# Loads and clearing for the causal attention moved into the normalization ahead of it

### What does this kernel compute?

```python
h = tok(x)
h = h + relative_attention(layernorm(h))
h = h + ffn_block(layernorm(h))      # the change acts here
h = h + wide_attention(layernorm(h))
h = h + moe(layernorm(h))

def ffn_block(x):                    # x: tokens x 64
    n = rmsnorm(x, ln1_w)            # the two norms are done in one pass
    q, k, v = n @ wq.T, n @ wk.T, n @ wv.T      # 4 query heads, 2 key heads of 16
    q, k = q*cos + rotate_half(q)*sin, k*cos + rotate_half(k)*sin
    y = softmax(causal(q @ k.T / 4)) @ v
    x = x + y @ wo.T
    return x + experts(rmsnorm(x, ln2_w))
```

### Which lines change?

A new object holds the three weight tiles and two semaphores. The normalization's block now issues the five loads behind its own load of the norm's weights, clears the five operand tiles and fills the value tile's fixed columns on GpSimd. The ones in the key tiles are written at the head of the constants' block by GpSimd, where VectorE wrote them. All tiles concerned are allocated ahead of the normalization. What each step computes is unchanged.

```diff
-def normalize_twice(m, src, dst, eps, eps_again, gamma=None, beta=None, once=None):
+def normalize_twice(m, src, dst, eps, eps_again, gamma=None, beta=None, once=None, early=None):
...
                 sp.dma_start(affine[:, k * D:(k + 1) * D], v.partition_broadcast(P)).then_inc(loaded, 16)
+            if early:
+                early.load(sp)
+
+        @block.gpsimd
+        def _(pool):
+            if early:
+                early.clear(pool)
...
+class CausalEarly:
+    def __init__(self, m, a, QS, KS, Vall, C, mask, c):
+        self.m, self.a, self.cleared_tiles, self.Vall = m, a, QS + KS, Vall
...
+        self.loads = ((self.wqk, "causal_qk"), (self.wv, "causal_v"), (self.rope, "rope_table"), (C, "causal_out"), (mask, "causal_mask"))
...
+    def load(self, sp):
+        for tile, name in self.loads:
+            sp.dma_start(tile[:], self.a[name]).then_inc(self.loaded, 16)
+
+    def clear(self, pool):
+        nc, V = self.m.nc, self.Vall[:].rearrange("p (b k t w) -> p b k t w", b=B, k=2, t=TPB)
+        for t in self.cleared_tiles:
+            nc.gpsimd.memset(t[:].bitcast(F32), 0.0).then_inc(self.zeroed, 1)
+        nc.gpsimd.memset(V[:, :, :, :, 16:17], 1.0)
+        nc.gpsimd.memset(V[:, :, :, :, 17:32], 0.0)
...
 def causal_constants(...):
         @block.sync
         def _(sp):
-            for tile, name in ((wqk, "causal_qk"), (wv, "causal_v"), (rope, "rope_table"), (C, "causal_out"), (mask, "causal_mask")):
-                sp.dma_start(tile[:], a[name]).then_inc(loaded, 16)
             sp.wait_ge(cleared, 2 * len(KS))
...
         @block.gpsimd
         def _(pool):
-            for t in QS + KS:
-                nc.gpsimd.memset(t[:].bitcast(F32), 0.0).then_inc(zeroed, 1)
+            pool.wait_ge(early.zeroed, len(QS + KS))
+            for n, t in enumerate(KS):
+                for half in (0, D):
+                    nc.gpsimd.memset(t[half:half + 1, :].bitcast(F32), 1.0).then_inc(cleared, 1)
+            pool.wait_ge(cleared, 2 * len(KS))
...
         @block.vector
         def _(dve):
-            nc.vector.memset(V[:, :, :, :, 16:17], 1.0)
-            nc.vector.memset(V[:, :, :, :, 17:32], 0.0)
-            dve.wait_ge(zeroed, len(QS + KS))
-            for t in KS:
-                for half in (0, D):
-                    nc.vector.memset(t[half:half + 1, :].bitcast(F32), 1.0).then_inc(cleared, 1)
             dve.wait_ge(loaded, 80)
```

More of the change, by code:

```diff
@@ L685, with causal_constants @@
     projected, load, constants, bounced = False, None, (), None
-def causal_constants(m, a, Y, R, Vall, QS, KS, C, mask, q_in, k_in):
+class CausalEarly:
+    def __init__(self, m, a, QS, KS, Vall, C, mask, c):
+        self.m, self.a, self.cleared_tiles, self.Vall = m, a, QS + KS, Vall
+        self.wqk, self.wv = m.sbuf("early_wqk1", [D, 2 * 96], F32, c), m.sbuf("early_wv1", [D, 32], F32, c)
+        self.rope = m.sbuf("early_rope", [96, 2 * S], F32, c)
+        self.loads = ((self.wqk, "causal_qk"), (self.wv, "causal_v"), (self.rope, "rope_table"), (C, "causal_out"), (mask, "causal_mask"))
+        self.loaded, self.zeroed = m.sem("early_loaded1"), m.sem("early_zeroed1")
+    def load(self, sp):
[7 more added lines that the diff above has]
+        nc.gpsimd.memset(V[:, :, :, :, 17:32], 0.0)
+def causal_constants(m, early, Y, R, Vall, QS, KS, q_in, k_in):
     nc, tag = m.nc, m.stage("cconst")
@@ L694, in causal_constants @@
     with ExitStack() as c:
-        wqk, wv = m.sbuf(tag + "_wqk", [D, 2 * QK], F32, c), m.sbuf(tag + "_wv", [D, 32], F32, c)
-        rope = m.sbuf(tag + "_rope", [QK, 2 * S], F32, c)
+        wqk, wv, rope, loaded = early.wqk, early.wv, early.rope, early.loaded
         XT = [m.sbuf(f"{tag}_XT{k}", [D, BANK], F32, c) for k in range(2)]
         products = [m.sbuf(f"{tag}_products{k}", [QK, 2 * BANK], F32, c) for k in range(2)]
-        loaded, turned, copied, made, valued, multiplied, kept_v, summed, rounded_s, split, cleared, zeroed = (
-            m.sem(tag + n) for n in ("_loaded _turned _copied _made _valued _multiplied _kept_v _summed _rounded _split "
-                                     "_cleared _zeroed").split())
+        turned, copied, made, valued, multiplied, kept_v, summed, rounded_s, split, cleared = (
+            m.sem(tag + n) for n in ("_turned _copied _made _valued _multiplied _kept_v _summed _rounded _split _cleared").split())
         block = c.enter_context(nc.Block())
@@ L1904, in tower @@
         m.renew_semaphores()
-        normalize_twice(m, m.H, Y, LN_EPS, RMS_EPS, gamma=a["ln1_w"], once=X)
         with ExitStack() as c:
@@ L1914, in tower @@
             q_in, k_in = ([m.sem(f"{n}_in{k}") for k in range(3)] for n in ("causal_Q", "causal_K"))
-            causal_constants(m, a, Y, R, Vall, QS, KS, C, mask, q_in, k_in)
+            with ExitStack() as before:
+                early = CausalEarly(m, a, QS, KS, Vall, C, mask, before)
+                normalize_twice(m, m.H, Y, LN_EPS, RMS_EPS, gamma=a["ln1_w"], once=X, early=early)
+                causal_constants(m, early, Y, R, Vall, QS, KS, q_in, k_in)
             probs = [m.sbuf(f"causal_probs{k}", [P, BANK], F32, c)[:] for k in range(8)]
```

### What does the profiler show before the change?

How to read it: one execution, slowest core, us unless ns; L and a number is a source line. 1 busy time by engine, 2 the same in 40 slices (tenths; PEclk the granted TensorE clock), 3 DMA queues, 4 the chain that set the end, 5 groups by cost and what they waited for, 6 DMA issues and landing times. The chain is left out here.

```text
span 2874.5 us, 44444 instructions
## 1 busy us (share of the span) xinstructions
PE 2462.8 (86%) x16536; PEld 1420.4 (49%) x16536; DVE 1803.0 (63%) x3657; ACT 1305.1 (45%) x2521; POOL 464.2 (16%) x1186
## 2 busy tenths in 40 slices
PE   5488888888885888866867999999999999999667
PEld 4356666665663444434434555555555554555343
DVE  6555555555554688847765666666666666666444
ACT  2134444444443166643332555555555555555434
POOL 3423333333333122220000000000000000000000
PEclk9589999999997599977986999999999999999879
DMA  3713113330201322100000000000000000000000
GB/s 133 169 29 53 26 29 53 53 52 4 51 1 29 55 34 35 12 27 1 1 4 6 2 2 2 2 2 2 2 2 2 2 2 2 2 2 2 2 19 14
DMA packets 38132, 66.25 MB, mean 23 GB/s; under 512 B 24817, under 2 KB 26177, under 8 KB 32897
## 3 DMA queue, kind: packets, MB, share of 16 engines
q1 hardware_dynamic: 37922, 63.41, 11.4%
HBM read 30.68 MB, written 10.49 MB: 14 GB/s over the span
## 5 line engine op out<-in xcount | busy, mean ns | idle before, releaser
L1356 DVE TENSOR_REDUCE wide_part<-psum 128x1 f32<-128x512 f32 x1024 | 655.9, 682 | 156.5 <-PE psum L1339 150.9
L569 ACT ACTIVATE wide_probs<-psum 128x512 f32<-128x512 f32 x1024 | 528.8, 603 | 375.2 <-PE psum L1351 373.5
L536 PE MATMUL psum<-wide_probs,X 128*64 128x512 f32 x2048 | 495.7, 605 | 0.0
L1183 DVE TENSOR_REDUCE relative_part<-psum 128x1 f32<-128x512 f32 x360 | 233.1, 687 | 120.2 <-PE psum L1155 62.5
L1339 PE MATMUL psum<-XH,wide_QH 64*128 64x512 f32 x1024 | 241.4, 464 | 29.4 <-DVE wide_part L1356 28.7
L536 PEld LDWEIGHTS psum<-wide_probs,X 128*64 128x64 f32 x2048 | 124.3, 136 | 231.9 <-issue 148.7
L676 POOL TENSOR_TENSOR H<-H,wide_scaled 128x256 f32<-128x256 f32 x64 | 47.4, 741 | 1156.6 <-DVE wide_scaled L617 1156.6
L1346 PE MATMUL psum<-wide_QH,XH 64*128 64x512 f32 x512 | 201.5, 394 | 0.0
L1350 PE MATMUL psum<-wide_QH,XL 64*128 64x512 f32 x512 | 201.3, 393 | 0.0
L1351 PE MATMUL psum<-wide_QH,XL 64*128 64x512 f32 x512 | 201.1, 393 | 0.0
L1347 PE MATMUL psum<-wide_QH,XH 64*128 64x512 f32 x512 | 201.0, 393 | 0.0
(11 more groups left out here) (347 smaller groups left out, 5020.9 us busy)
## 6 DMA issues: line engine op xcount, KB each, us to landing
rel_L<-turned SPq DMA_DIRECT2D x32, 512.0 KB, 11.9
turned<-rel_L SPq DMA_DIRECT2D x32, 256.0 KB, 2.6
rel_Q<-rel_R SPq DMA_DIRECT2D x48, 128.0 KB, 5.8
rel_K<-rel_R SPq DMA_DIRECT2D x48, 128.0 KB, 6.2
causal_Q<-turned SPq DMA_DIRECT2D x42, 128.0 KB, 5.3
causal_K<-turned SPq DMA_DIRECT2D x18, 128.0 KB, 5.9
rel_R<-tokens_dram SPq DMA_DIRECT2D x4, 512.0 KB, 5.5
early_turn<-rel_turn_dram SPq DMA_DIRECT2D x1, 2048.0 KB, 9.5
```

Of the source, the lines that this page charges most:

```text
L536: last = nc.tensor.matmul(m.bank(O_BANK)[g * W:(g + 1) * W, seen:], ops.values_of(i.g, i.y * GROUP + r), probs[(i.cycle * GROUP + r) % AHE ...
L569: nc.scalar.activation(probs[n % AHEAD][:, seen:], m.bank(S0 + n % SBANKS)[:, seen:], ACT.Exp).then_inc(exp_done, 1)
L1183: return nc.vector.tensor_reduce(out, bank, axis=AX.X, op=ALU.max)
L1356: ops.maximum = lambda i, r, bank, out: nc.vector.tensor_reduce(out, bank, axis=AX.X, op=ALU.max)
```

### How long did it take before?

| What | Value |
|---|---|
| measured time, median of three | 2877.41 us (2877.25 to 2880.54) |
| the profiled execution's own time | 2876.19 us |
| its span | 2874.5 us |
| TensorE busy in the span | 2462.8 us (86%) |
| normalization, 896.0 to 912.6 us | VectorE busy 14.89, GpSimd 0.00, DMA share 0.01 |
| head of the constants, 912.6 to 924.5 us | TensorE busy 0.00, VectorE 2.73, GpSimd 8.79, DMA share 0.72 |
| rest of the constants, 924.5 to 976.9 us | TensorE busy 49.52 |
| granted clock of TensorE | 0.50 from 924.5 to 976.9 and from 1000 to 1004, 1.00 from 1006 to 1010 |

### Did it help?

About level: a run takes 0.40% less time than it did.

The kernel went from a median of 2876.07 us to 2865.53 us over twelve runs of each; the ratio is 0.9960, with a 95% interval of 0.9951 to 0.9969. The executions of one kernel spread over some 10 us (2859.14 to 2871.57 us with the change), as much as the gain itself. So the experiments are read from the stage concerned inside their traces: from the start of the normalization's first reduction to the first matmul of the causal scores. Each kernel was traced once, but like parts agree from trace to trace: from the first reduction to the next block it takes 16.15 us wherever no clearing holds the normalization up (three traces), and from TensorE's start to the first scores 52.84 to 52.87 us in five of the six.

What follows compares the result with a forecast made beforehand. TensorE's start, idle until the last of five loads, was taken to set the stage's end. Terms: -11.3 us for that wait, +1.2 us for the held scalar operation, sum -10.1 us, giving 2867.3 us, range 2862.5 to 2872.0 us.

Steps and rivals of the forecast that it cites:

- Removing the wait for the loads gives 11.3 us.: Start of the constants' block: loads issued about 16 us earlier let TensorE start at 913.2 instead of 924.52, removing 11.3 us.
- The rows of ones that VectorE writes into the key tiles end just as the first products are ready at 930.78, and cost next to nothing today.: Constants' block before the change: VectorE's ones finish just as first products are ready at 930.78, costing next to nothing.
- Writing the ones on GpSimd adds about nothing.: Constants' block: four rows on GpSimd take 7.4 us; its first addition, 7.6 us behind TensorE's start, is due then anyway.
- The scalar operation of the normalization loses 1.2 us to a clearing under way.: Normalization, line 234: its one tiny scalar operation, held to the end of a GpSimd clearing, loses about 1.2 us.
- The strongest way to no gain: GpSimd's clearing holds all of VectorE's normalization for 10 us and the later clock rise takes the rest: 2878 us.
- The clock's rise may stay put.: Clock rise near 1005 us: if it moves with the work, the whole gain stays; if not, some is lost.

### Why was the prediction right?

The prediction was 2867.3 us with a range of 2862.5 to 2872.0 us; measured were 2865.53 us, and 10.5 us less than before (8.9 to 14.1 us by the 95% interval) where 10.1 us had been forecast.

The main cause: between the normalization and the first transposition TensorE stood idle for 11.53 us, waiting for constants that were requested only there. With loads and clearing ahead of that point the wait is 0.04 us, and the stage, from the normalization's first reduction to the first matmul of the causal scores, fell from 80.55 to 70.07 us. It takes both moves. With the loads alone moved the stage took 76.41 us, with the clearing alone 81.89 us; the separate effects, -4.14 and +1.34 us, add up to -2.8 us, not to the -10.48 us of both together.

In the kernel before, VectorE's last row of ones ends at 930.75 us, right ahead of its first product at 930.78:

```profile
928.99 1.76 DVE L770 MEMSET causal_K<- 1x2048 f32 x1 [0.48 <-issue]
```

Point by point:

- *Removing the wait for the loads gives 11.3 us.* It gave 11.49 us: TensorE started 0.04 us into the block where 0.2 us had been allowed. But the prediction put this whole term down to the loads, on the ground that TensorE's start sets the stage's end. With the loads alone moved TensorE started just as early, and the stage's end came only 4.14 us earlier; the rest opens only when the clearing is out of the way too.
- *The rows of ones that VectorE writes into the key tiles end just as the first products are ready at 930.78, and cost next to nothing today.* At 930.78 VectorE starts the first product; it was ready earlier. After the change, where VectorE does wait for TensorE, the first product starts 5.65 us behind TensorE's start, and by that, as an estimate, it was ready at about 930.2 before. So the clearing with its ones was a second wait, which ended some 0.6 us behind the first. That cost the stage nothing, as the prediction says (52.87 us from TensorE's start to the first scores, 52.84 after the change), but when the loads alone came early it became the wait that counts, and TensorE stood still for 7.31 us ahead of its third chunk. The sum came out because the change moved the clearing as well, for which the prediction had counted a cost and no gain: that part was luck.
- *Writing the ones on GpSimd adds about nothing.* So it was: the four rows took 7.35 us and ended 0.38 us behind the products that GpSimd's first addition needs, and the stage was not longer for it. With the ones back on VectorE the stage took the same 70.07 us, since two chunks in flight absorb a first product that starts later.
- *The scalar operation of the normalization loses 1.2 us to a clearing under way.* It lost 1.04 us: 1.22 us instead of 0.18, and it ended at 905.37 us, right behind GpSimd's second clearing, which ended at 905.34. With the clearing told to start only behind it, it took 0.18 us and the stage 69.03 us; with the loads alone moved it took 0.18 us too. The Trainium skill, "SBUF — State Buffer", section "Who interferes with whom", says that VectorE's tensor_scalar can take the port pair that it shares with GpSimd and is then fully blocked while GpSimd holds it, and that an operation with two inputs in SBUF contends only with a GpSimd instruction that reads SBUF. The traces agree on both: the scalar operation was held, while the two-tile operations kept 2.36 us, and 2.29 us with the clearing told to start later, beside clearings, which only write.
- *The strongest way to no gain, all of the normalization held for 10 us by the clearing,* did not come: it became 1.04 us longer.
- *The clock's rise may stay put.* It did not. It came 108.9 us after the first reduction before and 98.8 us after it now, and to the end of the attention the gain was 10.75 us, so nothing was lost there.

What stays open is small: why, with the clearing alone moved, TensorE's wait for the loads ended 0.30 us later in the block than before, and whether it would again. The gain of 1.04 us from clearing later is shown in the stage of one trace, not in the time of the whole kernel.

### What carries over to other kernels?

Before crediting a wait, look for the one that ends just behind it, and compare them at the operation that needs both: here the first product was ready at about 930.2 us by the loads, and the clearing with its ones ended at 930.75 us. The loads alone gave 4.14 us, the clearing alone lost 1.34 us, and both gave 10.48 us. Loads and clearing that depend on nothing go into the block ahead, if the engines and the queue stand idle there, and their cost is read from the operations that they meet. Here the scalar operation at the head of VectorE's chain was worth passing before GpSimd began to clear, 1.04 us of the stage; the reductions, the reciprocals and the two-tile operations were not held.

### What did the runs show of the hardware that was not expected?

TensorE's clock stayed at the lower level through work that the profile shows as almost unbroken. After the change TensorE was busy for 49.49 of 52.44 us while the queries, keys and values were made, and the granted clock was 0.50 all through; it rose to 1.00 only in the attention, at about 1000.6 us. The same held before. What tells these stretches apart was not tried. Not every operation of VectorE with at most one input is held beside a clearing: its own small clearings (0.06 us), the reduction of the squares (2.35 us) and a reciprocal (0.35 us) took as long beside GpSimd's as without, where the scalar operation took 1.22 us instead of 0.18. GpSimd took as long to fill one row of 2048 elements as to clear 128 such rows, about 1.8 us each.
